# Chunk-major order and per-chunk waits for the projections, one broadcast bank in attention

**Profiler page.** One profiled execution on the slowest core, in us unless ns is written; L12 is line 12 of the kernel. 1 busy time (PEld: TensorE's weight loads), 2 busy tenths in 40 slices (PEclk: granted clock), 3 DMA queues, 4 the chain that ended last, 5 costly groups with the idle time before them and its releaser, 6 DMA issues.

```text
span 7978.1 us, 77907 instructions; the slowest of 8 cores (7920.9 to 7978.1 us)
## 1 busy us (share of the span) xinstructions
PE 5689.9 (71%) x21912; PEld 2166.3 (27%) x21912; DVE 2140.0 (27%) x3361; ACT 1981.9 (25%) x3520; POOL 170.7 (2%) x206
## 2 busy tenths in 40 slices
PE   5767775363888549999999999999631334248992
PEld 1222221021222114444444444444200111013330
DVE  3101112334111232222222222222337443330113
ACT  1256662123666211111111111111110333112110
POOL 0000000000000000000000000000000110000000
PEclk7755667675666779999999999999865667569885
DMA  2000001200000032323323232332120000322103
GB/s 64 11 1 1 1 1 56 82 16 6 1 1 1 11 64 53 74 43 64 74 53 74 53 64 45 65 73 52 49 78 4 12 12 18 91 48 51 22 3 82
DMA packets 82929, 313.96 MB, mean 39 GB/s; under 512 B 10136, under 2 KB 10520, under 8 KB 63032
## 3 DMA queue, kind: packets, MB, share of 16 engines
q0 software_dynamic: 26112, 207.99, 13.7%
q1 hardware_dynamic: 56416, 101.00, 4.4%
HBM read 483.31 MB, written 33.62 MB: 65 GB/s over the span
## 4 chain that ended last, share of the span: by engine, by line
PE 64%; DVE 11%; DMA 9%; ACT 8%; issue 6%; SPq 1%; POOL 1%; DVEq 0%; ACTq 0%; POOLq 0%
PE B_pso L1052 11%; PE B_psg L1013 11%; PE B_psg L1020 11%; PE D_psi L1510 3%; PE D_pso L1529 3%; PE A_pmm L292 3%; PE A_pss L360 3%; PE C_pmm L1200 2%; PE B_pav L795 2%; PE A_pav L388 2%; ACT B_E L119 2%; ACT A_E L119 2%; PE B_pss L768 2%; DMA DT_xr<-xm 2%; PE B_pss L763 1%
## 5 line engine op out<-in xcount | busy, mean ns | idle before, releaser
L1013 PE MATMUL B_psg<-B_H,B_w1s 128*128 128x512 bf16 x4096 | 969.2, 379 | 48.7 <-DVE B_R L119 28.2
L1020 PE MATMUL B_psg<-B_H,B_w3s 128*128 128x512 bf16 x4096 | 967.7, 379 | 0.0
L1052 PE MATMUL B_pso<-B_gall,B_w2b 128*128 128x512 bf16 x4096 | 899.5, 382 | 2.5 <-issue 1.1
L119 ACT ACTIVATE B_gsil<-B_psg 128x512 f32<-128x512 f32 x512 | 306.0, 598 | 1889.6 <-PE B_psg L1013 1889.5
L119 DVE TENSOR_TENSOR B_gall<-B_gsil,B_psg 128x512 bf16<-128x512 f32 x512 | 352.3, 688 | 1465.6 <-PE B_psg L1020 1432.0
L1013 PEld LDWEIGHTS B_psg<-B_H,B_w1s 128*128 128x128 bf16 x4096 | 399.9, 98 | 536.7 <-issue 58.1
L1052 PEld LDWEIGHTS B_pso<-B_gall,B_w2b 128*128 128x128 bf16 x4096 | 400.8, 98 | 510.8 <-issue 41.1
L1020 PEld LDWEIGHTS B_psg<-B_H,B_w3s 128*128 128x128 bf16 x4096 | 400.9, 98 | 483.7 <-issue 3.3
L1200 PE MATMUL C_pmm<-C_xk,C_wk 128*128 128x512 bf16 x256 | 75.2, 466 | 451.0 <-DMA C_wk<-c_wkT 451.0
L119 ACT ACTIVATE B_E<-B_pss 128x512 bf16<-128x512 f32 (+3 forms) x640 | 341.6, 534 | 134.6 <-PE B_pss L768 77.8
L119 ACT ACTIVATE A_E<-A_pss 128x512 bf16<-128x512 f32 (+3 forms) x640 | 341.6, 534 | 110.9 <-PE A_pss L360 54.4
(11 more groups left out here) (309 smaller groups left out, 4891.9 us busy)
## 6 DMA issues: line engine op xcount, KB each, us to landing
B_w1s<-b_w1T POOLq DMA_DIRECT2D x64, 1024.0 KB, 7.5
B_w3s<-b_w3T POOLq DMA_DIRECT2D x64, 1024.0 KB, 12.0
B_w2b<-b_w2T POOLq DMA_DIRECT2D x8, 4096.0 KB, 25.8
A_xc<-xin SPq DMA_DIRECT2D x32, 256.0 KB, 3.6
A_xr<-xin SPq DMA_DIRECT2D x32, 256.0 KB, 3.2
xm<-A_ost SPq DMA_DIRECT2D x32, 256.0 KB, 2.4
B_xc<-xm SPq DMA_DIRECT2D x32, 256.0 KB, 3.2
BT_xr<-xm SPq DMA_DIRECT2D x32, 256.0 KB, 3.2
```

The lines of the kernel that those rows point to most:

```text
L119: instr = real(*a, **kw)
L1013: mm = t.matmul(ps_g1[:], w1s[sb][:, dt * CH + fs * 128: dt * CH + (fs + 1) * 128], H[:, dt * T + c * CH:dt * T + (c + 1) * CH], start=(dt ...
L1020: mm = t.matmul(ps_g3[:], w3s[sb][:, dt * CH + fs * 128: dt * CH + (fs + 1) * 128], H[:, dt * T + c * CH:dt * T + (c + 1) * CH], start=(dt ...
L1052: mm = t.matmul(ps_o[pb][:], w2b[:, ft * 1024 + ot * 128: ft * 1024 + (ot + 1) * 128], g_all[:, ft * 1024 + ch * CH: ft * 1024 + (ch + 1) ...
```

**Starting point.**

| what | value |
| --- | --- |
| device time, the lower of two timed runs | 7980.1 us |
| device time of the profiled execution | 7979.7 us |
| span of the profiled core | 7978.1 us |
| TensorE matmul busy | 5689.9 us (71%) |
| VectorE busy | 2140.0 us (27%) |
| ScalarE busy | 1981.9 us (25%) |
| chain that ended last | PE 64%, DVE 11%, DMA 9%, ACT 8%, issue 6% |
| granted TensorE clock, mean of a core | 0.782 to 0.790 |

**Computes.**

```
x = x + LN(causal_attention(LN(x)))         # 16 heads of 64                       -> phase A
x = x + LN(gqa_attention + moe (LN(x)))     # rmsnorm, rope, 4 kv heads,
                                            # 8 experts of 2048, top 2             -> phase B
x = x + LN(rwkv_time_mix(LN(x)))            # k, v, r projections and a scan       -> phase C
x = x + LN(lora_expert_ffn(LN(x)))          # gate, 1024 -> 4096 -> 1024, relu     -> phase D
```

**Patch.**

- In phase A the two loops of the q, k and v projections are exchanged: chunks outside, output tiles inside. The formula of `pb` stays.
- The projections of phases A and B and the gate, LoRA and first feed-forward matmuls of phase D wait for the chunk of the normalised input that they read, where they waited for all chunks.
- In the attention of phases A and B the two banks `ps_bc[0]`, `ps_bc[1]` become one, shared by both heads.
- The closing layernorms of phases B, C and D wait for the last write of the whole phase, where they waited for the last write of their chunk.

```diff
@@ phase_l0attn: layernorm of the input
+                u_chunk = [None] * NCH
...
+                    u_chunk[c] = [uc_tok[NDT - 1]]
@@ phase_l0attn: projections
-                    for ot in range(NDT):
-                        for c in range(NCH):
+                    for c in range(NCH):
+                        for ot in range(NDT):
                             pb = (ot * NCH + c) % 2
                             ps = ps_mm[pb]
-                            ctx.waits(t, [evac_toks.get(pb)] + u_tok + wtok)
+                            ctx.waits(t, [evac_toks.get(pb)] + u_chunk[c] + wtok)
@@ phase_l0attn: attention (phase_l0ffn alike)
-                ps_bc = [P3("A_pbc0", [HD, CH]), P3("A_pbc1", [HD, CH])]
+                ps_bc = P3("A_pbc", [HD, CH])
...
-                            ctx.waits(t, [rc_tok, bc_free[hp]])
-                            mm = t.matmul(ps_bc[hp][:], CONST["onesrow"][0:1, 0:HD], rd[hp][:],
+                            ctx.waits(t, [rc_tok, bc_free])
+                            mm = t.matmul(ps_bc[:], CONST["onesrow"][0:1, 0:HD], rd[hp][:],
                                           start=True, stop=True)
...
-                                in0=un[hp][:], in1=ps_bc[hp][:], op=ALU.mult)
-                            bc_free[hp] = nm_tok
+                                in0=un[hp][:], in1=ps_bc[:], op=ALU.mult)
+                            bc_free = nm_tok
@@ phase_l0ffn: projections
-                        ctx.waits(t, [evac_toks.get(pb)] + h_tok + wtok)
+                        ctx.waits(t, [evac_toks.get(pb)] + h_chunk[c] + wtok)
@@ emit_ln_residual_store (closing layernorm of phases B, C, D)
-        ytc = y_toks_per_chunk[c] if y_toks_per_chunk is not None else y_toks
         st_tok = emit_ln_stats_chunk(ctx, ytiles, ps_mean, ps_msq, sq,
-                                     CONST, [ytc] * NDT, psum_free)
+                                     CONST, [y_toks] * NDT, psum_free)
@@ phase_l1ffn
-                ctx.waits(t, gt + [glast] + u_tok)
+                ctx.waits(t, gt + [glast] + u_chunk[c])
...
-                ctx.waits(t, att + [xa_last] + u_tok)
+                ctx.waits(t, att + [xa_last] + u_chunk[c])
...
-                            ctx.waits(t, [i_free.get(pb)] + wtoki + u_tok)
+                            ctx.waits(t, [i_free.get(pb)] + wtoki + u_chunk[c])
```

More of the change, by code:

```diff
@@ L343, in phase_l0attn @@
                 av_free = [None, None]
-                bc_free = [None, None]
+                bc_free = None
                 un_free = [None, None]
@@ L410, in phase_l0attn @@
                                 out=attn_o[pb_h:pb_h + HD, dt_h * T + qc * CH:dt_h * T + (qc + 1) * CH],
-                                in0=un[hp][:], in1=ps_bc[hp][:], op=ALU.mult)
-                            bc_free[hp] = nm_tok
+                                in0=un[hp][:], in1=ps_bc[:], op=ALU.mult)
+                            bc_free = nm_tok
                             un_free[hp] = nm_tok
-                ph["attn_done"] = [bc_free[0], bc_free[1]]
+                ph["attn_done"] = [bc_free]
         with contextlib.ExitStack() as es4:
@@ L489, in emit_rms_apply @@
 def emit_rms_apply(ctx, src_full, dst_full, w_pp, CONST, rows, sq, ps_msq,
-                   ps_bc1, pre_toks, psum_free, bc_free):
+                   ps_bc1, pre_toks, psum_free, bc_free, per_chunk=None):
     v = ctx.v
@@ L509, in emit_rms_apply, with emit_ln_residual_store @@
         bc_free.append(last)
+        if per_chunk is not None:
+            per_chunk[c] = [last]
     return [last]
-def emit_ln_residual_store(ctx, Yfull, xin, xout, CONST, alloc, palloc, y_toks, tag="T",
-                           y_toks_per_chunk=None):
+def emit_ln_residual_store(ctx, Yfull, xin, xout, CONST, alloc, palloc, y_toks, tag="T"):
     v, s, t, g, y = ctx.v, ctx.s, ctx.t, ctx.g, ctx.y
@@ L626, in phase_l0ffn @@
             ctx.waits(v, [lt])
+            h_chunk = [None] * NCH
             h_tok = emit_rms_apply(ctx, R, H, ln1, CONST, rows, sq, ps_msq, ps_bc1,
-                                   r_tok, {}, [])
+                                   r_tok, {}, [], per_chunk=h_chunk)
         if True:
@@ L734, in phase_l0ffn @@
                 ps_av = [P5("B_pav0", [128, CH]), P5("B_pav1", [128, CH])]
-                ps_bc = [P5("B_pbc0", [HD, CH]), P5("B_pbc1", [HD, CH])]
+                ps_bc = P5("B_pbc", [HD, CH])
                 bar5 = bar4
@@ L809, in phase_l0ffn @@
                             av_free[hp] = un_tok
-                            ctx.waits(t, [rc_tok2, bc_free[hp]])
-                            mm = t.matmul(ps_bc[hp][:], CONST["onesrow_b"][0:1, 0:HD], rd[hp][:],
+                            ctx.waits(t, [rc_tok2, bc_free])
+                            mm = t.matmul(ps_bc[:], CONST["onesrow_b"][0:1, 0:HD], rd[hp][:],
                                           start=True, stop=True)
@@ L817, in phase_l0ffn @@
                                            (h // 2) * T + qc * CH:(h // 2) * T + (qc + 1) * CH],
-                                in0=un[hp], in1=ps_bc[hp][:], op=ALU.mult)
-                            bc_free[hp] = nm_tok
+                                in0=un[hp], in1=ps_bc[:], op=ALU.mult)
+                            bc_free = nm_tok
                             un_free[hp] = nm_tok
-                attn_done = [bc_free[0], bc_free[1]]
+                attn_done = [bc_free]
             with contextlib.ExitStack() as es6:
@@ L969, in phase_l0ffn @@
         b_done = None
-        r_final = [None] * NCH
         slab_guard = [None, None]
@@ L1065, in phase_l0ffn @@
                             evac[pb] = radd
-                            if e == NEXP - 1:
-                                r_final[c] = [radd]
                     b_done = radd
@@ L1075, in phase_l0ffn @@
             PT = lambda n, sh: esT.enter_context(nc.psum_tensor(n, sh, F32))
-            return emit_ln_residual_store(ctx, R, xin, xout, CONST, ST, PT, moe_tok, tag="BT",
-                                          y_toks_per_chunk=r_final)
+            return emit_ln_residual_store(ctx, R, xin, xout, CONST, ST, PT, moe_tok, tag="BT")
 def phase_l1attn(ctx, xin, xout, W, CONST, start_toks=()):
@@ L1269, in phase_l1attn @@
             evac = {}
-            yp_final = [None] * NCH
             for ot in range(NDT):
@@ L1283, in phase_l1attn @@
                                             in_=ps_mm[pb][:], func=AF.Identity)
-                    if ot == NDT - 1:
-                        yp_final[c] = [evac[pb]]
             ytok = [evac.get(0), evac.get(1)]
@@ L1289, in phase_l1attn @@
                 P5 = lambda n, sh: es5.enter_context(nc.psum_tensor(n, sh, F32))
-                return emit_ln_residual_store(ctx, Yp, xin, xout, CONST, S5, P5, ytok, tag="CT",
-                                              y_toks_per_chunk=yp_final)
+                return emit_ln_residual_store(ctx, Yp, xin, xout, CONST, S5, P5, ytok, tag="CT")
 def host_prep_C(inputs):
@@ L1494, in phase_l1ffn @@
                 y_last = None
-                yd_final = [None] * NCH
                 for fsb in range(4):
@@ L1547, in phase_l1ffn @@
                                 o_free[pb] = y_last
-                            if fsb == 3 and ot == NDT - 1:
-                                yd_final[c] = [y_last]
                 y_toks = [y_last]
@@ L1554, in phase_l1ffn @@
             P4 = lambda n, sh: es4.enter_context(nc.psum_tensor(n, sh, F32))
-            return emit_ln_residual_store(ctx, Y, xin, xout, CONST, S4, P4, y_toks, tag="DT",
-                                          y_toks_per_chunk=yd_final)
+            return emit_ln_residual_store(ctx, Y, xin, xout, CONST, S4, P4, y_toks, tag="DT")
 def host_prep_D(inputs):
```

**Predicted.** The prediction took phase A's q and k projections as bound by TensorE at clock 1.00. It summed 7980 + 160 (projections) + 10 (broadcast bank) + 5 (closing layernorms) = 8155 us and predicted 8150 us, range 8045 to 8185.

**After the run.** Change in run time: +1.2%.

The changed kernel is slower: 1.0121 times the time before, 95% interval 1.0083 to 1.0159. On 7962.5 us, the median before, that is about 96 us, by the interval 66 to 127 us: a change clear of the noise, but within 2%.

What follows compares the result with a forecast made beforehand.

Steps and rivals of the forecast that it cites:

- The per-chunk waits remove nothing: Phase A projections: they start when their weights land, and that load still waits for the whole layernorm; no gain.
- The shared bank stops TensorE 56 times: Phase A q and k projections: consecutive groups use one bank, TensorE waits 1.1 us per copy, about 62 us.
- The clock falls to the lower level in the q and k stretch: Phase A q and k: at the v stretch's speed, groups and gaps take 283 us instead of 108, 175 us more.
- the 15 us: Phase A q and k: back-to-back groups at each change of chunk may give some 15 us back.
- The broadcast bank shared by both heads: Phase A attention: the second head's matmul waits for the first head's multiplication, 32 times, perhaps 10 us.
- The closing layernorms of phases B, C and D: Ends of phases B, C and D: later closing layernorms cost some 2 us each; 5 us in the sum.
- Its own strongest alternative: Phase A q and k: clock stays 1.00 through 1.1 us gaps, 8057 us; chance of within 2% 0.45.
- the other two terms: Phase A's shared broadcast bank, 10 us, and the later closing layernorms, 5 us in the sum.

**Why the direction was right and the size twice too large.**

The main cause of the slowdown is that consecutive projection groups of phase A write one PSUM bank, so that TensorE waits for VectorE's copy of q or k before it may start the next group. The bank is the parity of `ot * 4 + c`, and with the chunks in the outer loop that parity stays for 8 groups in a row. The profile after has 56 such waits of 1.12 us, and the stretch of q and k grew from 114.5 to 188.1 us. With the banks alternating again in the new order, and all other parts of the change kept, the stretch took 114.3 us on four of the cores, and the median span of a core was 7943.9 us against 7941.7 us before and 8021.8 us with the change. With the old order and every group in one bank it was 8031.9 us.

Point by point, the prediction said:

- The per-chunk waits remove nothing, because the weights are loaded behind a barrier over the whole layernorm. Right: TensorE waited 31.1 us for them after and 31.6 us before. A wait made finer gains nothing while another wait of the same instruction ends later.
- The shared bank stops TensorE 56 times for about 1.1 us, 62 us in all. Right in mechanism and number, a little low in size. The wait is 1.12 us, but groups that followed each other every 1.72 us now follow every 3.00 us, 1.28 us more, and 56 * 1.28 = 72 us. The missing 0.16 us is the end of the last matmul: 8 matmuls followed by a wait take 1.89 us from the first start to the last end (the profile models the ends of matmuls), where in an unbroken stream a group takes 1.72 us.
- The clock falls to the lower level in the q and k stretch, which adds 175 - 62 - 15 = 98 us (the 15 us are what the prediction gave back for the changes of chunk). **This is the step that failed.** It was carried over from the v stretch, where TensorE was busy 143 of 223 us at a clock of 0.59. In the changed kernel TensorE is busy 58 of 89 us in the k stretch, a share of 65% against 64%, and the clock is 1.00, the level of 2.4 GHz. The waits at full clock account for 72 of the 74 us by which the stretch grew. When every copy of q and k was made twice, so that the wait grew to 1.91 us, TensorE was busy 116 of 220 us, and the clock was 0.98: one to four groups of a core ran slowly, the rest at full speed. So the busy share of a stretch did not tell its clock, and a wait of 1.1 us after each group did not bring it down. In the v stretch each group is followed by a copy and four small transposes with waits of about 1.0, 0.7 and 0.4 us between them. Which part of that pattern goes with the low clock there was not tried, and the cause stays open.
- The broadcast bank shared by both heads costs 10 us in phase A. Too high, as far as the traces tell: on the profiled cores the waits for it grew from 7.3 to 32.3 us, while the wait for the head's own row shrank from 19.3 to 8.7 us; the attention stretch, by the medians of the cores, grew from 737.2 to 740.5 us, which is less than its spread over the cores (731.8 to 745.4 us after). No run had this part of the change alone. In phase B, where that product is one bfloat16 matmul of 0.4 us instead of two float32 matmuls of 0.6 us, it cost nothing.
- The closing layernorms of phases B, C and D start some 2 us later each. Right for phase B (1.88 us of wait that was not there); in phases C and D it was 0.9 and 1.1 us.

The sum by what was measured: 72 us for the shared bank of the projections, 3 for attention and 4 for the closing layernorms, 79 us in all, and the median span of a core grew by 80 us. The 7 us beside the 72 are not shown by the whole times: with the banks alternating and those parts kept, the median span was only 2 us above the kernel before. The prediction had 175 us in all (8155 - 7980) and gave the range 8045 to 8185 us; the lowest run took 8027.0 us. Its own strongest alternative, a clock that stays at full speed, gave 62 + 15 = 77 us and a change within 2%, and that is what happened: it had a chance of 0.45 against 0.53, by an analogy with one stretch. That its 77 us come so near to 80 is partly luck: the waits were taken 10 us too low, the other two terms 8 us too high.

The Trainium skill bears on this in TensorE: Matmul & The Clock Gate, section "A second HAM failure mode: psum-queue depth-cycling": it describes a kernel that cycles through PSUM banks, in which the short idle times between matmul groups make the clock go to and fro between its two levels. By that rule slow groups would have come again and again in the q and k stretch. Where the waits were 1.12 us, once in 3.00 us, this case's trace does not agree: the groups took 1.89 us each and the clock was 1.00 for 89 us. Where a second copy made them 1.91 us it agrees in part: on every core one to four of the 64 groups were slow and the next ones fast again, and the clock was 0.97 to 0.99 over 220 us.

**What to carry to other kernels.**

When two loops are exchanged, work out again every index that chooses a buffer by a parity of the loop variables: `(ot * NCH + c) % 2` alternates only while `c`, which enters with factor 1, is the inner loop; a count that goes up by one for each group would have survived the exchange. Price a handover that nothing hides from the profile, as the producer's drain (the end of its last instruction, which an unbroken stream hides), plus the consumer's instruction, plus the two gaps between one engine's end and the other's start: here 0.17 us of drain (1.89 - 1.72), a copy of 0.69 us and gaps of 0.17 and 0.25 us, 1.28 us in all, where only 1.1 us had been counted. Do not carry a clock level from one stretch to another because their busy shares are alike: keep the two levels as two cases, each with its price.

**What the runs showed that was not expected.**

TensorE's clock told more than its busy share. When every copy of q and k was made twice, it was busy 116 of 220 us in the q and k stretch at a clock of 0.98, and 138 of 211 us in the v stretch at 0.52: the busier stretch had the lower clock. The slow clock itself makes an engine look busier, since every matmul then takes twice as long (8 matmuls took 3.45 us in the v stretch before and 1.89 us in the q stretch after).

On two of the eight cores of the profiled run after, the clock stood at a third value in the q and k stretch. Timeline of core 6, TensorE alone, and its window:

```profile
170.06 1.89 PE L294 MATMUL A_pmm<-A_U,A_w 128*128 128x512 bf16 x8 [1.12 <-DVE A_qT L119]
...
185.09 2.26 PE L294 MATMUL A_pmm<-A_U,A_w 128*128 128x512 bf16 x8 [1.12 <-DVE A_qT L119]
```

```profile
180.00:330.00 150.00, 103.73 (x371) 36.40 (x369) 31.82 (x46) 0.00 (x0) 0.53 (x1) 0.81 0.07 14
```

The groups went from 1.89 to 2.26 us behind the same wait, and the granted clock from 180 to 330 us was 0.81, between the two usual levels; core 7 had 0.81 as well, while cores 4 and 5 of the same die had 1.00 from 180 to 330 us of their own spans. Cores 6 and 7 needed 207.9 and 204.6 us for the stretch of q and k, the other six 185.9 to 189.2 us. It is not a matter of the shared bank: with the banks alternating in the new order, cores 0 and 1 of the profiled run had 0.81 from 160 to 240 us and needed 138.0 and 138.9 us, where the other six needed 113.4 to 114.8 us. The Trainium skill, TensorE: Matmul & The Clock Gate, section "Seeing it yourself", names a peak-current limiter that takes a whole die to 13/16 of the full clock, 81.2%, when at least three of its cores run dense matmuls. The value agrees with the 0.81 here. The condition does not fit: in the changed kernel all eight cores were busy with matmuls for at least 2491 of the 2550 us from 3150 to 5700 us, at a clock of 0.99 or 1.00, and two cores of a die stood at 0.81 where the other two showed 1.00. What lowers the clock on those two stays open.
